# Small bias loads moved behind ScalarE's first split of x, and the dummy products at the start of TensorE's program cut into three parts

## The chip, the cores and the metric

The program runs on all 8 cores of one Trainium2 chip. Each core takes one eighth of the 64 graphs (8 graphs of 128 rows by 384 columns) and its own copy of all the weights; the cores exchange nothing. The metric is the device time of the slowest core in microseconds (us). A core has five engines with one instruction stream each: TensorE (PE; its weight loads are shown as PEld), VectorE (DVE), ScalarE (ACT), GpSimd (POOL) and SyncE (SP). They meet only through semaphores. Here SP and ACT issue DMA transfers; such an issue takes its place in the stream of the engine that issues it.

## The reference

Four blocks follow one another. Each adds a graph network's output to x and normalises the rows.

```
x = _layernorm(x + _L0_gnn_ref(x, adj, Wq, bq, Wk, bk, Wv, bv, beta))   # 12 heads, scores + beta*adj, masked by adj
x = _layernorm(x + _L1_gnn_ref(x, adj, Wl, bl, Ws, bs, Wr, br, ...))    # two layers of attention over the graph
x = _layernorm(x + _L2_gnn_ref(x, adj, adj, Wq, Wk, Wv, bv, Wo, bo))    # 12 heads, adj as an additive bias
x = _layernorm(x + _L3_gnn_ref(x, adj, W_left, W_right, W_lin, ...))    # two layers, left and right scores
```

The change lies in the first microseconds of the first block, where q = x Wq + bq, k = x Wk + bk and v = x Wv + bv are made, and scores = (q kT)/sqrt(32) + beta*adj.

## The kernel before, in words

A core works on pairs of graphs (k = 0 to 3 in the blocks 0 and 1, k = 4 to 7 in the blocks 2 and 3; g = 0 or 1 within a pair). The order of the work is written out by hand, as a list of calls for each engine; nothing is scheduled at run time. Products with weights are made in three passes (lines 103 to 105), since each operand is split into a rounded part ("high", written by ACT) and the rest ("low", written by DVE).

At the start, the following stand in order on each engine:

- SP issues x of graph 0 (line 444), the first third of Wq (441), x of graph 1, the other two thirds of Wq, Wk (429), adj of the first pair, Wv, and then rows and x of the other graphs.
- ACT issues three small loads (`load_small_rows`, lines 1164 to 1166): q_bias and k_bias (128x3 numbers each) and beta, one number copied into 128 partitions. All three count on one semaphore, `small_rows_loaded`. Then it rounds the transposed x of graph 0 and of graph 1 (`x_high`, 1188) and the thirds of Wq (`split_first_high`, 1171).
- PE makes 20 dummy products of a tile of zeros (`warm_up`, line 758) in two parts of 6 and 14, transposes x of graph 0 and of graph 1 (`transpose_x`, 543) and goes on to the products with Wq (`project_q`, from line 103). The first of those waits for the low parts of both graphs and of the first third of Wq.
- DVE fills the tile of zeros and then calls

```
    scale_biases()          # waits for small_rows_loaded >= 48, that is for all three small loads
    x_low(0, 0)
    x_low(0, 1)
    split_first_low(0)
```

`scale_biases` (1711, 1712) makes -beta and the scaled q_bias. A DVE instruction that waits holds everything behind it in DVE's list. The first user of its results on ACT is `q_out(0, 0)`, behind the first products, and on POOL `edges(0)`.

Of the kernel before, what the change touches and what calls it, by code (L numbers as in the profile page):

```python
# [91 lines left out]
def row(vec, n=D):  # L92

    return vec.rearrange("(o n) -> o n", o=1).broadcast_to([P, n])
# [226 lines left out]
def bank_x(k, g):  # L321
    return X_BANKS[k // PAIRS][g]

def bank_q(k, m):
    return Q_BANKS[k // PAIRS][m // 2]
# [22 lines left out]
def bank_u(k, s, g):  # L349
    return SCORE_BANKS[k // PAIRS][kind(k, s)][g]  # L350
# [167 lines left out]
    sp.wait_ge(core.out_stored, 16 * 2 * PAIRS)  # L518

WARM_UPS = 6, 14
IDENTITY_READY, CONSTS = 3, 8

def tensor_program(pe, core):
# [8 lines left out]
    def transpose_x(k, g):  # L534
        if k < PAIRS:
            pe.wait_ge(core.x_loaded[g if k == 0 else 2], 16)
        else:

            pe.wait_ge(core.x_ready, 2 * k + g + 1)
        bank = bank_x(k, g)  # L540
        banks.claim(bank, core.xT_low_ready, 2 * k + g + 1)
        for c in range(CH):
            mm = pe.transpose(ps[:, bank, c * P:(c + 1) * P], core.x[:, 2 * (k % PAIRS) + g, c * P:(c + 1) * P], ident[:, :])
        mm.then_inc(core.xT_done, 1)

    def project(k, m, matrix, bank, done, ready):
        if matrix > 0:
            weights.need(matrix)
        if m == 0:
            pe.wait_ge(core.xT_low_ready, 2 * k + 2)  # L550
        if m != 1:
            banks.claim(bank, ready, 3 * k + (2 if m == 0 else 3))
        wh, wl = weight_of(matrix)
        cols = slice(m * P, (m + 1) * P)
        at = (m % 2) * 2 * P
        first = matrix == 0 and m == 0
        mm = split_matmul(pe, ps[:, bank, at:at + 2 * P], [
            (wh[:, c, cols], wl[:, c, cols], core.xT_high[:, c, :], core.xT_low[:, c, :]) for c in range(CH)],
            (lambda c: pe.wait_ge(core.first_low_split, c + 1)) if first else None)
        if m != 0:  # L560
            mm.then_inc(done, 1)

    def project_q(k, m):
        project(k, m, L0_Q if k < PAIRS else L2_Q, bank_q(k, m), core.q_done, core.q_ready)
# [188 lines left out]
    def warm_up(part):  # L753

        if part == 0:
            pe.wait_ge(core.warm_ready, 1)
        for _ in range(WARM_UPS[part]):
            pe.matmul(ps[:, bank_u(0, 0, 0), 0:P], core.probs[:, 0, 0, :], core.probs[:, 0, 0, :], start=True, stop=True)
# [2 lines left out]
    pe.wait_ge(core.consts, IDENTITY_READY)  # L761

    warm_up(1)
    transpose_x(0, 0)
    transpose_x(0, 1)
    project_q(0, 0)
    project_q(0, 1)
    project_q(0, 2)
# [389 lines left out]
def scalar_program(act, core, a):  # L1159
    ps = core.psum  # L1160

    def load_small_rows():

        act.dma_start(core.q_bias[:, :], a["L0_gnn_bq"]).then_inc(core.small_rows_loaded, 16)
        act.dma_start(core.k_bias[:, :], a["L0_gnn_bk"]).then_inc(core.small_rows_loaded, 16)
        act.dma_start(core.beta[:, :], row(a["L0_gnn_beta"], 1)).then_inc(core.small_rows_loaded, 16)
# [14 lines left out]
    def x_high(k, g):  # L1181
        act.wait_ge(core.xT_done, 2 * k + g + 1)
        if k > 0 and g == GA:

            act.wait_ge(core.q_done, 2 * k)
            act.wait_ge(core.k_done, 2 * k)
            act.wait_ge(core.v_done, 2 * k)
        act.activation(core.xT_high[:, :, g * P:(g + 1) * P],
                       ps[:, bank_x(k, g), 0:D].rearrange("p (c t) -> p c t", c=CH), ACT.Copy).then_inc(core.xT_high_ready, 1)
# [144 lines left out]
                       bias=core.ln_shift[:, s, g:g + 1]).then_inc(core.centred[s], 1)  # L1334

    load_small_rows()
    x_high(0, 0)
    x_high(0, 1)
    split_first_high(0)  # L1340
    split_first_high(1)
# [1654 lines left out]
def build_program(nc, shapes):  # L2996
    a = {name: nc.dram_tensor(f"in_{name}_dram", shape, F32, kind="ExternalInput").ap() for name, shape in shapes.items()}
    out = nc.dram_tensor("out_0_dram", shapes["x"], F32, kind="ExternalOutput").ap()
    with ExitStack() as ctx:
        core = Core(nc, ctx)  # L3000
        with nc.Block() as block:
            @block.sync
            def _(sp):
                load_and_store(sp, core, a, out)

            @block.gpsimd
            def _(pool):
                gpsimd_program(pool, core)

            @block.scalar  # L3010
            def _(act):
                scalar_program(act, core, a)

            @block.vector
            def _(dve):
                vector_program(dve, core)

            @block.tensor
            def _(pe):
                tensor_program(pe, core)  # L3020
# [29 lines left out]
```

## Time and profile before

| | us |
|---|---|
| median of 3 runs | 408.5 |
| the three runs | 407.92, 408.5, 459.06 |
| profiled execution, its time | 409.13 |
| profiled execution, span of the slowest core (core 1) | 407.4 |
| spans of the 8 cores | 403.3 to 407.4 |
| PE busy in that span | 388.0 (95%) |

The profile is of one execution of its own; the span runs from a core's first instruction to its last, so 1.73 us of the profiled execution's 409.13 lie outside it. All rows are of core 1 unless another core is named, and all times of rows are from the start of the span of the core they belong to.
### The profile page before, as it was taken

To read this page: it belongs to the slowest core of one execution; us is meant where nothing else is said; L and a number is where in the kernel's file an instruction comes from. 1 tells how busy PE (TensorE), PEld (TensorE's weight loads), DVE (VectorE), ACT (ScalarE), POOL (GpSimd) and SP (SyncE) were. 2 spreads that over 40 slices of the span, in tenths; PEclk is the share of its full clock that TensorE was granted. 3 is DMA by queue.
4 is the path that set the end of the run, shared out by engine and by line. 5 is a ranking of instruction groups with operands and counts; after the bars stand their busy time and mean duration, and the time that the engine had idled before them with its cause. 6 is when DMAs were issued, how large, how long until landed. Compare 5 with 4: busy or idle time off the path is not lost. (4 is left out here: it accounts for less than half of the span.)

```text
span 407.4 us, 9388 instructions; the slowest of 8 cores (403.3 to 407.4 us)
## 1 busy us (share of the span) xinstructions
PE 388.0 (95%) x3192; PEld 358.7 (88%) x3192; DVE 290.7 (71%) x1069; ACT 232.3 (57%) x721; POOL 201.4 (49%) x303
## 2 busy tenths in 40 slices
PE   7899999999999999999999999999999999999980
PEld 7889998889998899899988899998999999999860
DVE  0564768558678768887999888968764746467786
ACT  1568986785722734231728888858774353444452
POOL 2400250741355644756476673360873462476786
PEclk9899999999999999999999999999999999999996
DMA  5991034002200000401006112112000000000012
GB/s 153 269 241 51 2 90 147 7 1 60 87 30 2 3 0 2 116 2 58 2 2 117 21 42 83 37 59 60 2 2 2 3 10 2 14 2 18 4 55 82
DMA packets 15215, 19.74 MB, mean 48 GB/s; under 512 B 1344, under 2 KB 15168, under 8 KB 15168
## 3 DMA queue, kind: packets, MB, share of 16 engines
q1 hardware_dynamic: 14736, 19.14, 17.0%
q8 instruction: 26, 0.43, 0.4%
q14 instruction: 21, 0.17, 0.1%
q10 hardware_dynamic: 432, 0.00, 0.1%
HBM read 17.57 MB, written 1.57 MB: 47 GB/s over the span
## 5 line engine op out<-in xcount | busy, mean ns | idle before, releaser
L1216 ACT ACTIVATE probs<-scores,neg_max 128x128 f32<-128x128 f32 x192 | 74.4, 393 | 13.0 <-DVE neg_max L1754 12.6
L103 PE MATMUL psum<-high,hT_low 128*128 128x384 f32 x192 | 69.8, 364 | 0.0
L104 PE MATMUL psum<-low,hT_high 128*128 128x384 f32 x192 | 64.9, 338 | 0.0
L105 PE MATMUL psum<-high,hT_high 128*128 128x384 f32 x192 | 64.8, 337 | 0.0
L1754 DVE CUSTOM_DVE_ANT_0 scores<-psum,edge_bias 128x128 f32<-128x128 f32 x192 | 43.0, 285 | 7.5 <-issue 4.3
L103 PE MATMUL psum<-xT_high,low 128*128 128x256 f32 x144 | 42.9, 298 | 2.1 <-DVE low L1698 1.7
L103 PE MATMUL psum<-hT_high,low 128*128 128x256 f32 x144 | 41.8, 290 | 0.6 <-DVE hT_low L1928 0.6
L2764 POOL TENSOR_TENSOR z<-z,gain 128x384 f32<-128x384 f32 x28 | 28.6, 1023 | 26.7 <-DVE z L1922 17.2
L105 PE MATMUL psum<-xT_high,high 128*128 128x256 f32 x144 | 40.9, 284 | 0.0
L1247 ACT ACTIVATE x<-y,y_shift,y_rstd 128x384 f32<-128x384 f32 x30 | 21.1, 705 | 34.8 <-POOL y_shift L2737 34.6
L104 PE MATMUL psum<-xT_low,high 128*128 128x256 f32 x144 | 40.9, 284 | 0.0
L105 PE MATMUL psum<-hT_high,high 128*128 128x256 f32 x144 | 40.6, 282 | 0.0
L104 PE MATMUL psum<-hT_low,high 128*128 128x256 f32 x144 | 40.5, 281 | 0.0
L2730 POOL TENSOR_TENSOR y_vareps<-y_meanvar,ln_eps 128x1 f32<-128x1 f32 x32 | 10.3, 321 | 61.1 <-DVE y_meanvar L1832 61.0
L103 PEld LDWEIGHTS psum<-high,hT_low 128*128 128x128 f32 x192 | 36.2, 188 | 2.2 <-issue 0.7
L104 PEld LDWEIGHTS psum<-low,hT_high 128*128 128x128 f32 x192 | 36.2, 189 | 1.1
L1216 ACT ACTIVATION_READ_ACCUMULATOR probs<-scores,neg_max 128x1 f32 x192 | 36.9, 192 | 0.0
L105 PEld LDWEIGHTS psum<-high,hT_high 128*128 128x128 f32 x192 | 36.0, 188 | 0.0
L2711 POOL TENSOR_TENSOR probs<-probs,row_scale 128x512 f32<-128x512 f32 x24 | 24.6, 1040 | 22.5 <-DVE row_scale L1774 22.5
L1896 DVE TENSOR_TENSOR linear<-psum,bias 128x384 f32<-128x384 f32 x48 | 26.2, 548 | 11.1 <-PE psum L105 8.3
L103 PEld LDWEIGHTS psum<-xT_high,low 128*128 128x128 f32 x144 | 27.8, 193 | 3.7 <-DVE xT_low L1718 2.5
L1224 ACT ACTIVATE probs<-psum 128x512 f32<-128x512 f32 x48 | 26.6, 592 | 7.3 <-PE psum L602 7.2
(151 smaller groups left out, 1116.5 us busy)
## 6 DMA issues: line engine op xcount, KB each, us to landing
out_dram<-x SPq DMA_DIRECT2D x8, 192.0 KB, 1.9
x<-in_x_dram SPq DMA_DIRECT2D x1, 1152.0 KB, 14.2
raw<-in_L_gnn_WlT_dram SPq DMA_DIRECT2D x2, 576.0 KB, 8.1
raw<-in_L_gnn_WsT_dram SPq DMA_DIRECT2D x2, 576.0 KB, 6.1
raw<-in_L_gnn_WrT_dram SPq DMA_DIRECT2D x2, 576.0 KB, 5.4
raw<-in_L_gnn_W_leftT_dram SPq DMA_DIRECT2D x2, 576.0 KB, 4.5
raw<-in_L_gnn_W_rightT_dram SPq DMA_DIRECT2D x2, 576.0 KB, 5.2
raw<-in_L_gnn_W_linT_dram SPq DMA_DIRECT2D x2, 576.0 KB, 4.6
```

The source lines that it names most:

```text
L103: pe.matmul(out, sl, mh, start=(i == 0), stop=False)
L104: pe.matmul(out, sh, ml, start=False, stop=False)
L105: last = pe.matmul(out, sh, mh, start=False, stop=(i == n - 1))
L1216: ins = act.activation(core.probs[:, g, pos, :], core.scores[:, g, pos, :], ACT.Exp, scale=-1.0, bias=core.neg_max[:, g, pos:pos + 1], acc ...
L1224: act.activation(core.probs[:, g, 4 * b:4 * b + 4, :].rearrange("p h q -> p (h q)"), ps[:, b, :], ACT.Copy).then_inc(core.pT_ready, 1)
L1247: act.activation(core.x[:, j % (2 * PAIRS), :], y_place(core, j), ACT.Identity, scale=core.y_rstd[:, g:g + 1], bias=core.y_shift[:, g:g + ...
L1754: dve.tensor_tensor_reduce(out=core.scores[:, g, pos, :], in0=ps[:, i, c * P:(c + 1) * P], in1=core.edge_bias[:, g, :], op0=ALU.add, op1=A ...
L1896: dve.tensor_tensor(core.linear[:, s, r, :], ps[:, bank_linear(k, s, g, r), 0:D], core.bias[:, s, r, :], ALU.add).then_inc(core.l1_lin_rea ...
L2711: pool.tensor_tensor(four, four, spread(core.row_scale[:, g, 4 * b:4 * b + 4], [P, 4, P]), ALU.mult).then_inc(core.probs_scaled, 1)
L2730: chain.done(pool.tensor_tensor(core.y_vareps[:, one], core.y_meanvar[:, g, 1:2], core.ln_eps[:, 0:1], ALU.add), ("vareps", j))
L2764: chain.done(pool.tensor_tensor(core.z[:, s, g, :], core.z[:, s, g, :], core.gain[:, s, :], ALU.mult), ("gain", k, s, g))
```

## The change

The three small loads stand behind ACT's first `x_high` now, so their issue waits, as that does, until PE has transposed graph 0. The dummy products become 6, 3 and 8 (17 in place of 20): 6 at the start, 3 behind the transposes of graph 0, 8 behind those of graph 1. DVE's list is the same.

```
-WARM_UPS = 6, 14
+WARM_UPS = 6, 3, 8
...
     pe.wait_ge(core.consts, IDENTITY_READY)
 
 
+    transpose_x(0, 0)
     warm_up(1)
-    transpose_x(0, 0)
     transpose_x(0, 1)
+    warm_up(2)
     project_q(0, 0)
...
+    x_high(0, 0)
     load_small_rows()
-    x_high(0, 0)
     x_high(0, 1)
     split_first_high(0)
```

On PE, at the very start of its program, the piece of the difference is this (line 758 is a dummy product, 543 a transpose, 103 and 104 the first products with Wq):

```order
-L758 MATMUL psum<-probs 128x128 x20
-L543 MATMUL psum<-ident,x 128x128 x6
+L758 MATMUL psum<-probs 128x128 x6
+L543 MATMUL psum<-ident,x 128x128 x3
+L758 MATMUL psum<-probs 128x128 x3
+L543 MATMUL psum<-ident,x 128x128 x3
+L758 MATMUL psum<-probs 128x128 x8
 L103 MATMUL psum<-xT_high,low 128x256
```

The transposes of graph 0 moved ahead of 14 dummy products; 8 dummy products now stand between the last transposes and the first product with Wq.

On ACT, at the start of its program, the order before is this (1164 to 1166 are the small loads, 1188 the rounding of x, 1171 that of the first third of Wq):

```order
L1164 DMA q_bias<-in_L_gnn_bq_dram 128x3
L1165 DMA k_bias<-in_L_gnn_bk_dram 128x3
L1166 DMA beta<-in_L_gnn_beta_dram 128x1
L1188 ACT_TABLE_LOAD
L1188 ACTIVATE xT_high<-psum 128x3x128 [waits xT_done] x2
L1171 ACTIVATE high<-raw 128x384 [waits first_loaded_0]
```

and with the change it is this (the lines are one further down):

```order
L1189 ACT_TABLE_LOAD
L1189 ACTIVATE xT_high<-psum 128x3x128 [waits xT_done]
L1165 DMA q_bias<-in_L_gnn_bq_dram 128x3
L1166 DMA k_bias<-in_L_gnn_bk_dram 128x3
L1167 DMA beta<-in_L_gnn_beta_dram 128x1
L1189 ACTIVATE xT_high<-psum 128x3x128 [waits xT_done]
L1172 ACTIVATE high<-raw 128x384 [waits first_loaded_0]
```

The three issues moved behind the first instruction that waits for `xT_done`, and ahead of the second; DVE's first instruction behind its fill still waits for the last of the three.

## Rows read from the trace of the kernel before

**Rows 1.** The page: the span, and busy time, share and instructions of PE.

```profile
span 407.4 us, 9388 instructions; the slowest of 8 cores (403.3 to 407.4 us)
PE 388.0 (95%) x3192; PEld 358.7 (88%) x3192; DVE 290.7 (71%) x1069; ACT 232.3 (57%) x721; POOL 201.4 (49%) x303
```

**Rows 2.** PE's waits from 9 us on: what, for whom, total, times, longest.

```profile
PE psum L103 <- DVE low L1698: 1.7, 1, 1.7
PE psum L543 <- DMA x<-in_x_dram: 1.3, 1, 1.3
PE psum L591 <- DVE neg_max L1754: 1.2, 2, 0.7
```

**Rows 3.** Spans and mean granted clock of cores 1 and 2.

```profile
core 1: 407.4 us, clock 0.986
core 2: 403.3 us, clock 0.990
```

**Rows 4.** Core 1 in order of time, 0 to 13 us: ACT, PE and DVE.

```profile
0.79 0.41 ACTq L1164 DMA_DIRECT2D q_bias<-in_L_gnn_bq_dram  x1
...
1.11 7.42 PE L758 MATMUL psum<-probs 128*128 128x128 f32 x40 [1.11 <-DVE probs L2024]
...
1.71 0.45 ACTq L1166 DMA_DIRECT2D beta<-in_L_gnn_beta_dram  x1
...
8.36 0.49 PE L543 MATMUL psum<-ident,x 128*128 128x128 f32 x3
...
8.89 0.49 ACT L1188 ACTIVATE xT_high<-psum 128x384 fp32r<-128x384 f32 x1 [5.42 <-PE psum L543]
...
10.27 0.15 DVE L1711 TENSOR_SCALAR minus_beta<-beta 128x1 f32<-128x1 f32 x1 [9.22 <-DMA beta<-in_L_gnn_beta_dram]
...
10.41 0.55 DVE L1718 TENSOR_TENSOR xT_low<-psum,xT_high 128x384 fp32r<-128x384 f32 x1
...
11.23 0.56 DVE L1718 TENSOR_TENSOR xT_low<-psum,xT_high 128x384 fp32r<-128x384 f32 x1 [0.27 <-ACT xT_high L1188]
...
12.40 0.36 PE L103 MATMUL psum<-xT_high,low 128*128 128x256 f32 x1 [1.73 <-DVE low L1698]
```

**Rows 5.** DMA issues of core 1, first and third in turn: KB, us to landing.

```profile
x<-in_x_dram SPq DMA_DIRECT2D x1, 192.0 KB, 3.2
q_bias<-in_L_gnn_bq_dram ACTq DMA_DIRECT2D x1, 1.5 KB, 3.3
...
x<-in_x_dram SPq DMA_DIRECT2D x1, 192.0 KB, 8.4
beta<-in_L_gnn_beta_dram ACTq DMA_DIRECT2D x1, 0.5 KB, 8.5
```

**Rows 6.** Order of time again: core 0, core 5, and two rows of core 2.

```profile
6.86 0.15 DVE L1711 TENSOR_SCALAR minus_beta<-beta 128x1 f32<-128x1 f32 x1 [5.81 <-DMA beta<-in_L_gnn_beta_dram]
...
8.47 0.15 DVE L1711 TENSOR_SCALAR minus_beta<-beta 128x1 f32<-128x1 f32 x1 [7.41 <-DMA beta<-in_L_gnn_beta_dram]
...
8.96 1.02 DVE L1718 TENSOR_TENSOR xT_low<-psum,xT_high 128x384 fp32r<-128x384 f32 x2 [0.60 <-ACT xT_high L1188]
...
10.59 0.36 PE L103 MATMUL psum<-xT_high,low 128*128 128x256 f32 x1 [1.87 <-DVE low L1698]
```

**Rows 7.** Stretches of core 1: window, engines' busy time (instructions), PEclk, DMA share, GB/s.

```profile
2.00:4.00 2.00, 2.00 (x11) 2.00 (x11) 0.00 (x0) 1.28 (x1) 1.15 (x9) 1.00 0.94 212
4.00:6.00 2.00, 2.00 (x12) 2.00 (x11) 0.00 (x0) 0.00 (x0) 0.00 (x0) 1.00 0.42 85
...
12.00:14.00 2.00, 1.60 (x11) 1.58 (x12) 1.19 (x3) 0.99 (x3) 0.00 (x0) 0.90 0.96 301
14.00:16.00 2.00, 2.00 (x11) 2.00 (x11) 1.36 (x1) 0.60 (x1) 1.31 (x1) 0.50 1.05 349
16.00:18.00 2.00, 2.00 (x15) 2.00 (x15) 0.76 (x1) 1.95 (x4) 1.84 (x3) 0.75 0.78 206
```

**Rows 8.** The same view of core 2, one stretch.

```profile
14.00:16.00 2.00, 2.00 (x19) 2.00 (x18) 1.37 (x1) 1.20 (x4) 0.30 (x1) 1.00 0.80 211
```

**Rows 9.** An issue of SP on core 1 behind six others.

```profile
4.11 3.20 SPq L429 DMA_DIRECT2D linear<-in_L_gnn_Wv_dram  x1
```

More of the change, by code:

```diff
@@ L518, in load_and_store @@
     sp.wait_ge(core.out_stored, 16 * 2 * PAIRS)
-WARM_UPS = 6, 14
+WARM_UPS = 6, 3, 8
 IDENTITY_READY, CONSTS = 3, 8
@@ L761, in tensor_program @@
     pe.wait_ge(core.consts, IDENTITY_READY)
+    transpose_x(0, 0)
     warm_up(1)
-    transpose_x(0, 0)
     transpose_x(0, 1)
+    warm_up(2)
     project_q(0, 0)
@@ L1334, in normalise3 @@
                        bias=core.ln_shift[:, s, g:g + 1]).then_inc(core.centred[s], 1)
+    x_high(0, 0)
     load_small_rows()
-    x_high(0, 0)
     x_high(0, 1)
```

## The prediction

> **What bounds the kernel now.** I read the page first: PE is busy for 388.0 of the 407.4 us of the slowest core's span [rows 1]. Then PE's waits from 9 us on: the two longest, 1.7 us for the low part of Wq and 1.3 us for x of graph 1, lie at the start, and the next, in two pieces, has 1.2 us [rows 2]. So behind its first product with Wq, PE runs nearly without a gap, and a start that is later by 1 us ends later by about 1 us. The cores show it: core 1 makes that product at 12.40 us [rows 4] and core 2 at 10.59 [rows 6], 1.8 us apart, and their spans are 407.4 and 403.3, 4.1 us apart [rows 3]. The other 2.3 us are in part the clock. Core 1 ran from 13.5 to 16.9 us at 1.2 GHz: its granted clock was 0.90, 0.50 and 0.75 in three stretches of 2 us, which is 2 x (0.10 + 0.50 + 0.25) = 1.7 us of full clock lost, with 11 PE records in a stretch where core 2, at 1.00, has 19 [rows 7, 8]. Ahead of the fall core 1's PE had made only three transposes between 8.9 and 12.4 us.
>
> What ends last ahead of the first product with Wq? On core 1, in order of time [rows 4]: the DVE waits 9.22 us for beta, until 10.27; then come two x_low of 0.55 us, the first third of Wq's low part, and the product. x of graph 1 lands at 1.70 + 8.4 = 10.1, beta at 1.71 + 8.5 = 10.2 [rows 5]. On core 2 the DVE waits 0.60 us for ACT, at 8.96, so there beta had landed a little ahead of its need [rows 6]. Before the change beta is thus a gate with little or no slack, although it was issued at 1.71 us.
>
> **The change part by part.** *Transposes of graph 0 forward.* x of graph 0 lands at 0.79 + 3.2 = 4.0 us [rows 5], yet its transposes run at 8.36, behind 40 passes of dummies that take 7.42 us [rows 4]. Now they stand behind 12 passes. From 2 to 4 us PE made 11 passes in 2.00 us [rows 7], 0.18 each, so 12 end at 1.11 + 2.2 = 3.3 and x sets the start, 4.0. From the first transpose to ACT's x_high it took 0.53 us at the fast pace [rows 4]; at half pace it would be 1.06, and I take 0.8. ACT passes its first x_high at T = 4.8 us (bounds 3.3 + 0.5 = 3.8 and 4.0 + 1.1 = 5.1). By itself this saves nothing: both graphs' low parts are needed.
>
> *Three small loads later.* ACT issues them from T instead of 0.79, so 4.0 us later. Removed from the first microseconds are packets that share the engines with x and Wq: while beta and x of graph 1 were under way the engines moved 85 GB/s, after 212 [rows 7]. x of graph 1 should so land sooner, at 5 to 7 us in place of 10.1 on core 1; the bounds are the 3.2 us of the first x (4.9) and no change (10.1). Queued behind the three issues on ACT (0.41 and 0.45 us each, 1.4 us in all, until 6.2) is only x_high of graph 1, which is covered by that landing and the transposes behind it.
>
> *What DVE does.* Its list is unchanged: scale_biases first, x_low and Wq's low parts behind it. So all of them, and PE behind them, wait for beta. From ACT's first issue to DVE's release it was 6.86 - 0.79 = 6.1 us on core 0, the shortest, and 10.27 - 0.79 = 9.5 on core 1, the longest; core 5, the latest of the other seven, took 7.7 [rows 4, 6]. The same three loads will have the same packets, with SP's loads of Wq, Wk, adj and Wv still in the same engines, so I keep this duration. I take 7.7, as the slowest of eight cores counts and core 1's value is one in eight. Nothing excludes less: q_bias alone landed 3.3 us after its issue [rows 5], and 0.92 us of issues and 3.3 would be 4.2.
>
> The Trainium skill, "DMA: Bandwidth & Descriptors", in "Rules for kernel authors", says to issue a DMA early, compute meanwhile and wait on its semaphore late, so that the fixed cost overlaps. It speaks against this part: the same 7.7 us would stand at the same place, but 4.0 us of them have no work beside them any more. The trace agrees as far as beta's 8.5 us, issued at 1.71, were just covered.
>
> *Behind beta.* From DVE's release to the first product it was 12.40 - 10.27 = 2.13 us on core 1, of which 0.27 was a wait for ACT that goes [rows 4]; 1.9 remain. First product with Wq: 4.8 + 7.7 + 1.9 = 14.4 us, against 12.40.
>
> *Dummies in three parts.* Three fewer, and none on the path: the 3 behind the first transposes take 6 x 0.18 = 1.1 us, the 8 behind the second 16 x 0.18 = 2.9 us at the slow pace. With x of graph 1 at 5 to 7 us they end at about 9 to 10.5, while PE waits until 14.4; their cover is DVE's wait. If that wait went, they would themselves hold the first product until about 9. They do not bridge the 4 to 5 us that follow. Core 1 shows what a gap of that length does: its clock fell soon after the products began. I expect the low clock on all cores, also those, as core 2, that had 1.00. For the slowest core that is no new cost: its 1.7 us were lost before too. Bounds: 0 more, or 1.7 back where the clock holds.
>
> **The sum.** 14.4 - 12.4 = +2.0 us on the profiled execution's 409.13: 411.1, I say 411.0. That execution stands 0.6 over the median of the runs, 408.5, and core 1's late landing is a part of that; the start that I forecast does not depend on it, so I do not subtract the 0.6. With the bounds of T and of beta: 3.8 + 6.1 + 1.9 = 11.8 us, 408.5 in all; 5.1 + 9.5 + 1.9 = 16.5 us, 413.2.
>
> **Rivals.** *Small loads land fast, so the change wins (0.2).* If beta's slow landing came from sharing the first rush with x, then later it may take 4.2 us: 4.8 + 4.2 + 1.9 = 10.9 us, which is 1.5 sooner than 12.4: 407.6, and 405.9 if the clock holds too, since PE then idles under 2 us behind the 8 dummies. It decides at beta landing by 12.4 - 1.9 = 10.5 us. For it: first x and q_bias landed within 0.1 us of each other, as did second x and beta [rows 5]. Against it: SP's loads of Wk, Wv and the other graphs fill the same engines then, and a load of 0.5 KB that drags the engines to 85 GB/s is slow by its own packets.
>
> The Trainium skill, same page, "Issuing engines are not separate DMA queues", says that loads issued by ACT and SP run on the same 16 engines and interleave. By that rule beta, issued later, meets Wk and Wv instead of x and is no faster; by that rule too, x of graph 1 gains. The paired landings on core 1 (10.1 and 10.2 us) agree.
>
> *It comes out even (0.13).* Beta lands near 10.5 to 11 us on the slowest core; x's gain and beta's loss cancel: 408.5 to 409.5.
>
> *ACT's issues stall (0.15).* SP's seventh issue took 3.20 us where the first ones took about 0.4 [rows 9]: behind a full list an issue is held. If ACT's first issue at 4.8 meets the same, beta and x_high of graph 1 move by up to 2.8 us more: 413.8. For it: the time is the same, 4.1 to 7.3. Against it: ACT's own list is empty then.
>
> **How the numbers follow.** The forecast has 0.52, the rivals 0.2, 0.13 and 0.15. The predicted time is the forecast's 411.0. The range 407.8 to 413.5 holds the forecast within its bounds, the even case, and the slower half of the fast case's start with the faster half of the stalled one; about 0.1 is left out on either side. Two per cent, about what a measurement of this kernel can tell from no change, is 8.2 us, and no case but a stalled one with two slow clocks comes near: faster 0.01, same 0.96, slower 0.03.
>
> **What would show it.** Right: DVE's row of minus_beta starts at 10.5 to 14 us with a wait for beta; x_high of graph 0 at 4 to 5 us, the three issues behind it; x of graph 1 landed by 7; PE idle from about 9 to 14 and the granted clock 0.50 then. Wrong: DVE's row ahead of 10.5, or the first product with Wq led by ACT or by x. The prediction falls with beta's duration; if beta takes less than 5.7 us from ACT's first issue, the sign turns.

## The result, and the profile after

The change is slower: 416.7 us in the median, against 408.2 for the kernel before in the same comparison, a ratio of 1.0224 (95%: 1.0203 to 1.0244). The forecast was 411.0, range 407.8 to 413.5. The ratio compares only executions in the faster of two states that both kernels show (in the slower one some cores run at a lower granted clock), while the medians hold all of them. The direction was forecast, the size was not: the loss, 9.1 us by the ratio, is more than four times the 2.0 us of the sum. The prediction gave 0.03 to a loss of over two per cent, which is what came.

The page of the changed kernel (span and PE), then two of the spans by core:

```profile
span 415.2 us, 9377 instructions; the slowest of 8 cores (411.8 to 415.2 us)
PE 386.6 (93%) x3186; PEld 357.8 (86%) x3186; DVE 291.0 (70%) x1069; ACT 232.6 (56%) x721; POOL 199.8 (48%) x303
...
core 1: 411.8 us, clock 0.978
...
core 5: 415.2 us, clock 0.974
```

These answer to [rows 1, 3]. PE is busy for 1.4 us less than before and its span is 7.8 us longer, so the time went into PE's idling. All eight cores' spans became longer. The profiled execution took 417.0 us; before it was 409.13.

PE's longest wait on core 5 (what, for whom, total, times, longest), which answers to [rows 2]:

```profile
PE psum L103 <- DVE low L1699: 13.0, 1, 13.0
...
PE psum L591 <- DVE neg_max L1755: 0.5, 1, 0.5
```

One wait of 13.0 us stands where core 1, the slowest before, had 1.7 and 1.3; over the eight cores it is 9.5 to 13.0 us now. What DVE did until then shows in the order of time on core 5 (start, duration, engine, line, tiles, and in brackets the idle time ahead with what ended it), to be read against [rows 4, 6]:

```profile
4.71 0.49 ACT L1189 ACTIVATE xT_high<-psum 128x384 fp32r<-128x384 f32 x1 [2.63 <-PE psum L543]
4.72 0.38 ACTq L1165 DMA_DIRECT2D q_bias<-in_L_gnn_bq_dram  x1
5.13 0.65 ACTq L1166 DMA_DIRECT2D k_bias<-in_L_gnn_bk_dram  x1
...
5.70 1.95 PE L758 MATMUL psum<-probs 128*128 128x128 f32 x16
5.81 0.63 ACTq L1167 DMA_DIRECT2D beta<-in_L_gnn_beta_dram  x1
...
6.49 0.49 ACT L1189 ACTIVATE xT_high<-psum 128x384 fp32r<-128x384 f32 x1 [1.28 <-PE psum L543]
...
18.91 0.15 DVE L1712 TENSOR_SCALAR minus_beta<-beta 128x1 f32<-128x1 f32 x1 [17.86 <-DMA beta<-in_L_gnn_beta_dram]
...
19.05 1.01 DVE L1719 TENSOR_TENSOR xT_low<-psum,xT_high 128x384 fp32r<-128x384 f32 x2
...
20.68 0.55 PE L103 MATMUL psum<-xT_high,low 128*128 128x256 f32 x1 [13.03 <-DVE low L1699]
```

Both x_high are done by 7 us and the last dummy at 7.65, so everything the first product needs from PE and ACT is there; DVE stands at its first call until beta lands at 18.9. From then it takes 20.68 - 18.91 = 1.77 us to the first product. Over the eight cores minus_beta starts at 15.94 to 18.91 us and the first product with Wq at 17.70 to 20.68, where it was 10.01 to 12.40.

DMA issues of core 5 (KB, us from issue to landing), against [rows 5]:

```profile
raw<-in_L_gnn_Wk_dram SPq DMA_DIRECT2D x1, 576.0 KB, 7.0
linear<-in_L_gnn_Wv_dram SPq DMA_DIRECT2D x1, 576.0 KB, 9.6
x<-in_x_dram SPq DMA_DIRECT2D x2, 192.0 KB, 3.1
...
q_bias<-in_L_gnn_bq_dram ACTq DMA_DIRECT2D x1, 1.5 KB, 7.6
k_bias<-in_L_gnn_bk_dram ACTq DMA_DIRECT2D x1, 1.5 KB, 10.3
beta<-in_L_gnn_beta_dram ACTq DMA_DIRECT2D x1, 0.5 KB, 13.1
```

Over the eight cores q_bias took 2.6 to 3.7 us before and takes 6.2 to 7.6 now; beta's 0.5 KB took 5.1 to 8.5 and takes 10.4 to 13.1. x of graph 1, which shares a line with x of graph 0 here, gained: the median of the two was 3.9 to 5.8 us before and is 3.1 to 3.9 now.

The granted clock, core 5 in stretches (window, engines' busy time with instructions, PEclk, DMA share, GB/s), against [rows 7]:

```profile
4.00:6.00 2.00, 2.00 (x16) 2.00 (x15) 0.00 (x0) 0.49 (x1) 0.00 (x0) 1.00 0.70 189
...
12.00:14.00 2.00, 0.00 (x0) 0.00 (x0) 0.00 (x0) 0.26 (x1) 0.00 (x0) 0.50 1.08 91
...
20.00:22.00 2.00, 1.32 (x6) 1.35 (x7) 2.00 (x5) 0.00 (x0) 1.91 (x2) 0.50 0.97 250
22.00:24.00 2.00, 2.00 (x11) 2.00 (x10) 2.00 (x2) 0.00 (x0) 0.29 (x1) 0.50 1.03 119
24.00:26.00 2.00, 2.00 (x13) 2.00 (x13) 0.77 (x1) 0.84 (x2) 0.00 (x0) 0.66 0.90 155
```

PE idles from 7.65 us on; from 12 us on its granted clock is 0.50 (1.2 GHz), and the first products run at it until about 25. PE's work behind 20.68 loses 1.32 x 0.5 + 2 x 0.5 + 2 x 0.34 = 2.3 us of full clock, where core 1 lost 1.7 before.

So the account closes, from core 1 of the one execution to core 5 of the other: 409.13 + (20.68 - 12.40) + (2.3 - 1.7) - (1.2 - 0.5), the last being PE's shorter wait for neg_max, is 417.3; measured were 417.0.

### The profile page after: what moved, and what is told of

It is laid out like the page before. It is cut to its first block and busy times, and to the rows that moved or that the text cites. A ratio compares the mean times of both kernels' runs of the same rounds, so it can differ in the third digit from the quotient of the medians.

```text
span 415.2 us, 9377 instructions; the slowest of 8 cores (411.8 to 415.2 us)
## 1 busy us (share of the span) xinstructions
PE 386.6 (93%) x3186; PEld 357.8 (86%) x3186; DVE 291.0 (70%) x1069; ACT 232.6 (56%) x721; POOL 199.8 (48%) x303
## 5 line engine op out<-in xcount | busy, mean ns | idle before, releaser
L1217 ACT ACTIVATE probs<-scores,neg_max 128x128 f32<-128x128 f32 x192 | 74.4, 393 | 13.2 <-DVE neg_max L1755 12.8
L103 PE MATMUL psum<-xT_high,low 128*128 128x256 f32 x144 | 43.1, 299 | 13.4 <-DVE low L1699 13.0
L1897 DVE TENSOR_TENSOR linear<-psum,bias 128x384 f32<-128x384 f32 x48 | 26.2, 547 | 11.2 <-PE psum L105 8.5
```

The lines of the kernel that those rows point to most:

```text
L103: pe.matmul(out, sl, mh, start=(i == 0), stop=False)
L1217: ins = act.activation(core.probs[:, g, pos, :], core.scores[:, g, pos, :], ACT.Exp, scale=-1.0, bias=core.neg_max[:, g, pos:pos + 1], acc ...
L1897: dve.tensor_tensor(core.linear[:, s, r, :], ps[:, bank_linear(k, s, g, r), 0:D], core.bias[:, s, r, :], ALU.add).then_inc(core.l1_lin_rea ...
```

## The experiments

Each comparison has its own runs of the kernel before on the same chip (medians 408.2 to 410.0), so the ratios are to be compared, not the medians. "Issue to release" is the time from ACT's first small issue to the start of minus_beta: 6.1 to 9.5 us over the eight cores of before (three of them in [rows 4, 6]), 11.4 to 14.2 over those of the changed kernel.

### Which part of the change costs the time

**The changed kernel with DVE's wait moved behind its splits.**

```
-    scale_biases()
     x_low(0, 0)
...
     split_low(2)
+    scale_biases()
```

> The changed kernel with scale_biases moved behind split_low(2) in DVE's list, so that x_low and Wq's low parts no longer stand behind the wait for beta; nothing else differs. Theory (the late loads cost their time because DVE's first wait holds the low parts): the first product with Wq starts at about 9 us in place of 17.7 to 20.7, PE makes its 54 products for q and k without a wait and stops once, ahead of project_v, until beta has landed at 16 to 19 us and q_out has run; about 407 to 409 us, 8 to 9 under the changed kernel. Rival (something else in the late start, the clock or the dummy products, holds PE): the first product stays behind 14 us and the time above 413.

Measured: 410.6 us, ratio 1.0032 (1.0001 to 1.0063). Core 1 in order of time:

```profile
8.48 0.36 PE L103 MATMUL psum<-xT_high,low 128*128 128x256 f32 x1 [0.55 <-DVE low L1699]
...
17.67 0.15 DVE L1712 TENSOR_SCALAR minus_beta<-beta 128x1 f32<-128x1 f32 x1 [1.81 <-DMA beta<-in_L_gnn_beta_dram]
```

PE's longest wait on that core:

```profile
PE psum L103 <- ACT qT L1201: 2.9, 1, 2.9
```

beta is as late as in the changed kernel, 17.3 to 18.2 us over the cores, but the first product comes at 8.5 to 10.7. About 8 of the changed kernel's 9 us of loss go. So the loss hangs on the place of DVE's wait, not on the late load as such. What is left is the next thing in line: PE waits 1.3 to 3.0 us ahead of the products with Wv, since ACT's qT needs the scaled q_bias, which is made behind minus_beta. That puts the time 1.6 us above the theory's 409.

The Trainium skill, "DMA: Bandwidth & Descriptors", "Rules for kernel authors", asks for an early issue and a late wait. This run beside the changed kernel agrees with the second half of it: a wait that moved from the front of DVE's list to behind its splits took the ratio from 1.0224 to 1.0032, with the issue unchanged.

**The dummies alone** (the changed kernel's PE list, before's order on ACT). The cut is against before.

```
-WARM_UPS = 6, 14
+WARM_UPS = 6, 3, 8
...
+    transpose_x(0, 0)
     warm_up(1)
-    transpose_x(0, 0)
     transpose_x(0, 1)
+    warm_up(2)
```

> The kernel before with only the dummy products in three parts (6, 3, 8); the small loads stay first on ACT. Theory: harmless, since x of graph 1 and beta still land at 6.6 to 10.2 us and set the start; 407 to 409.5 us, the same as before within 0.3%. Rival (the dummies' new places cost, by holding the products back or by letting the clock fall): the low clock on all eight cores and 409.5 to 411 us.

Measured: 408.75 us, ratio 0.9995 (0.9972 to 1.0017). Core 1, order of time:

```profile
8.56 0.90 PE L543 MATMUL psum<-ident,x 128*128 128x128 f32 x3 [2.33 <-DMA x<-in_x_dram]
...
9.83 0.15 DVE L1712 TENSOR_SCALAR minus_beta<-beta 128x1 f32<-128x1 f32 x1 [8.78 <-DMA beta<-in_L_gnn_beta_dram]
```

The dummies in three parts show neither a cost nor a gain. ACT's first x_high comes at 4.7 to 5.2 us, about as in the changed kernel, but x of graph 1 and beta still arrive late (8.6 and 9.8 us on core 1), and they decide.

**The issues alone** (before's dummies; the cut is against before).

```
+    x_high(0, 0)
     load_small_rows()
-    x_high(0, 0)
```

> The kernel before with only the issues of the small loads moved behind the first x_high; dummies 6 and 14 as before, so graph 0 is transposed at 7 to 8.5 us and the three issues start at about 8 to 9. Theory (the loss is the loads' lateness): beta lands about 3.5 us later still than in the changed kernel, at 19 to 23 us, first product 21 to 25, time 419 to 421. Rival (the loss needs the dummies' move as well): within 2 us of before.

Measured: 421.6 us, ratio 1.0286 (1.0230 to 1.0342), at least as bad as the whole change; the two intervals just overlap. With all dummies ahead, ACT reaches the issues at 7.7 to 9.0 us, and minus_beta starts at 17.0 to 23.8, 8.5 to 15.2 us later. So the moved issues carry the loss, and the dummies' new place lets ACT issue sooner, which seems to take a part of it back. Here ACT's issues also take long themselves, on core 5:

```profile
9.46 2.62 ACTq L1165 DMA_DIRECT2D k_bias<-in_L_gnn_bk_dram  x1
12.11 2.06 ACTq L1166 DMA_DIRECT2D beta<-in_L_gnn_beta_dram  x1
...
22.08 0.15 DVE L1711 TENSOR_SCALAR minus_beta<-beta 128x1 f32<-128x1 f32 x1 [21.03 <-DMA beta<-in_L_gnn_beta_dram]
```

### Why the small loads take so long

**SP holds Wk and all behind it until the small loads have landed** (changed kernel otherwise).

```
+    sp.wait_ge(core.small_rows_loaded, 48)
     load_matrix(1)
     load_adj(0, 0, 2)
```

> The changed kernel, but SP issues Wk and everything behind it only when the three small loads have landed, so that from about 6 us on the small loads have the DMA engines to themselves. Theory (the small loads were slow, 11.4 to 14.2 us from the first issue to DVE's release, because SP's transfers fill the same engines): that duration falls to 4 to 6.5 us, the first product starts at about 11 to 13 us, and the time is 408 to 413 us although Wk, adj, Wv and x come later. Rival (their own packets are slow, whatever runs beside them): still over 9 us, first product behind 15, and with all other loads held back by that long the time is above 418.

Measured: 412.2 us, ratio 1.0077 (1.0042 to 1.0112). Core 5's landings, its DVE in order of time, and PE's longest wait on core 6, the slowest:

```profile
q_bias<-in_L_gnn_bq_dram ACTq DMA_DIRECT2D x1, 1.5 KB, 2.9
k_bias<-in_L_gnn_bk_dram ACTq DMA_DIRECT2D x1, 1.5 KB, 2.7
beta<-in_L_gnn_beta_dram ACTq DMA_DIRECT2D x1, 0.5 KB, 2.6
```
```profile
8.27 0.15 DVE L1713 TENSOR_SCALAR minus_beta<-beta 128x1 f32<-128x1 f32 x1 [7.22 <-DMA beta<-in_L_gnn_beta_dram]
```
```profile
PE psum L103 <- DVE low L1706: 4.0, 1, 4.0
```

The same loads, issued by the same engine at 4.6 to 5.2 us (4.6 to 4.9 in the changed kernel), take 3.5 to 4.8 us from issue to release in place of 11.4 to 14.2. So the duration is made by SP's transfers and not by the loads' own packets. The kernel is still slower than before because the price moved: Wk is issued only at 8 to 10 us, and PE waits up to 4.0 us for its low part.

**SP holds later: behind Wk, and behind Wv.** In the first SP waits ahead of `load_adj(0, 0, 2)`, with Wk (0.59 MB) issued; in the second ahead of `load_v_bias(0)`, with Wk, one adj and Wv (1.31 MB) issued.

```
     load_matrix(1)
+    sp.wait_ge(core.small_rows_loaded, 48)     # first kernel
     load_adj(0, 0, 2)
     load_matrix(2)
+    sp.wait_ge(core.small_rows_loaded, 48)     # second kernel
     load_v_bias(0)
```

> The changed kernel in which SP, having issued Wk, waits until the three small loads have landed before it issues adj, Wv and all that stands behind them. Theory (a small load's landing grows with the bytes that SP has under way): ahead of the small loads there is now 0.58 MB of Wk more than in the version that held Wk too, some 2 us at the 300 GB/s of this stretch; ACT's first issue at 4.7, beta landed 5 to 7 us behind it (that version 3.5 to 4.8, the changed kernel 11.4 to 14.2), first product with Wq at 11.5 to 13.5. Wk is not late any more, Wv may be: 408 to 411, ratio 0.998 to 1.006. Rival (the delay comes only from the long queue of transfers behind adj, such as the rows copied to 128 partitions): as the version that held Wk, 3.5 to 4.8 us. Second rival (any SP transfer in the queue makes it as late as in the changed kernel): 9 us and more, 413 to 415.

> The changed kernel in which SP, having issued Wk, adj of the first pair and Wv (1.28 MB), waits until the three small loads have landed before it issues v_bias (one row copied to 128 partitions) and all that stands behind it. Theory (landing grows with the bytes that SP has under way): 1.28 MB more than in the version that held Wk, 4 to 5 us at 300 GB/s; beta landed 7 to 10 us behind ACT's first issue, first product at 13.5 to 16.5: 411 to 414, ratio 1.006 to 1.014. Rival (the rows copied to 128 partitions and what stands behind them make the delay): 3.5 to 6 us, first product at 10 to 12.5, 408 to 410. Second rival (any transfer at all): 11 us and more, as the changed kernel, 415 to 417.

Measured: 410.9 us, ratio 1.0064 (1.0030 to 1.0097), just above its theory's 1.006, and 412.3, ratio 1.0104 (1.0072 to 1.0137). The first product comes at 11.8 to 13.0 and 14.4 to 15.3 us. Core 5 of the first, DVE in order of time and landings, and then the same two of the second:

```profile
11.24 0.15 DVE L1713 TENSOR_SCALAR minus_beta<-beta 128x1 f32<-128x1 f32 x1 [10.19 <-DMA beta<-in_L_gnn_beta_dram]
```
```profile
raw<-in_L_gnn_Wk_dram SPq DMA_DIRECT2D x1, 576.0 KB, 7.6
...
beta<-in_L_gnn_beta_dram ACTq DMA_DIRECT2D x1, 0.5 KB, 5.5
```
```profile
12.73 0.15 DVE L1713 TENSOR_SCALAR minus_beta<-beta 128x1 f32<-128x1 f32 x1 [11.68 <-DMA beta<-in_L_gnn_beta_dram]
```
```profile
linear<-in_L_gnn_Wv_dram SPq DMA_DIRECT2D x1, 576.0 KB, 8.7
...
beta<-in_L_gnn_beta_dram ACTq DMA_DIRECT2D x1, 0.5 KB, 7.0
```

Issue to release over the eight cores is thus 3.5 to 4.8 us when SP holds Wk and all behind it, 5.3 to 6.4 with Wk, 7.9 to 8.8 with Wk, adj and Wv, and 11.4 to 14.2 with SP's whole list. It grows with what SP has under way, as the theory of both runs had it; neither rival (only the copied rows behind Wv; any transfer at all) fits a rise at every step. Where SP holds, beta lands about with SP's last load: in the first kernel Wk, issued at 3.10, lands at 10.7 and beta at 11.2, in the second Wv at 12.8 and beta at 12.7.

In the changed kernel, where SP holds nothing, the loads land in turn. On core 5 SP's issues of Wk and Wv at 3.10 and 4.10 us land at 10.1 and 13.7, ACT's three at 12.3, 15.4 and 18.9. So ACT's loads don't queue behind SP's list as a whole, yet each lands well behind the one before, 1.7 to 4.6 us over the cores. The Trainium skill, "DMA: Bandwidth & Descriptors", "Queues, rings and completion order", says that a DMA engine takes turns between the queues that have work, packet by packet. The landings of core 5, SP's and ACT's in turn, agree with it; how long one turn lasts no run here measured.

**beta read from 128 neighbouring words in place of one word 128 times** (its values are those of another vector, so the scores differ from the reference's).

```
-        act.dma_start(core.beta[:, :], row(a["L0_gnn_beta"], 1))...
+        act.dma_start(core.beta[:, :], a["L0_gnn_bv"][0:P].rearrange("(p o) -> p o", o=1))...
```

> The changed kernel, with beta's 128 numbers read from 128 neighbouring words (the first 128 of the bias of v) instead of 128 times from one word; beta's values are thereby others and the output is not the reference's. Theory (sharing with SP's transfers, the address does not matter): DVE's release stays at 15.5 to 19 us, the time within 1.5 us of the changed kernel's. Rival (128 reads of one word are what is slow): beta lands at least 3 us sooner and the time falls by 3 us or more.

Measured: 417.0 us, ratio 1.0198 (1.0159 to 1.0238). minus_beta starts at 14.4 to 18.2 us, on core 5 like this:

```profile
18.18 0.15 DVE L1712 TENSOR_SCALAR minus_beta<-beta 128x1 f32<-128x1 f32 x1 [17.13 <-DMA beta<-in_L_gnn_bv_dram]
```

Three cores start minus_beta ahead of the theory's 15.5 us, and issue to release is 9.7 to 13.4 us, 0.9 less in the mean than in the changed kernel. That all partitions read one address is at most a small part of the delay.

### Is there a version without the loss

**Early loads, three parts of dummies, DVE's wait behind the low parts of Wq.** It has the dummies of the change, ACT's order of before, and `scale_biases()` behind `split_first_low(2)`.

> The small loads first on ACT as before, the dummies in three parts as with the change, and scale_biases behind split_first_low(2) on DVE. It tells whether DVE's wait for beta was a bound before the change too. Theory (x of graph 1 lands together with beta, so the wait had almost no price before): first product 8.5 to 11 us, 406.5 to 408.5 us, 0 to 2 under before. Rival (beta held DVE by itself): first product ahead of 8.5 us on most cores and under 406.5.

Measured: 408.7 us, ratio 0.9989 (0.9962 to 1.0017). The ratio stays where it was, so the rival falls. PE waits 1.6 to 2.8 us for x over the cores, on core 5

```profile
PE psum L543 <- DMA x<-in_x_dram: 2.4, 1, 2.4
```

and makes the first product at 9.7 to 11.9 us. So taking DVE's wait for beta out of before's start brings nothing: x, which lands with beta there, is as late.

**SP issues the small loads, behind Wq and ahead of Wk**, with DVE's wait as in the last one.

```
     load_first(2)
+    sp.dma_start(core.q_bias...)   # k_bias, beta likewise
     load_matrix(1)
```

> Dummies in three parts, the three small loads issued by SP behind Wq (ahead of Wk), and scale_biases on DVE behind split_first_low(2). Theory (sharing): within SP's own list the small loads take their turn behind Wq, x of graph 1 lands at about 5 to 6 us without them, the first product starts at 8.5 to 9.5 us, beta lands by 9 to 11; Wk comes about 1 to 2 us later; 406 to 408.5 us. Rival (small packets are slow in any list and hold what stands behind them in the same list): Wk lands 4 us later or more, PE stops ahead of project_k, 409 to 412 us.

Measured: 409.8 us, ratio 1.0024 (1.0003 to 1.0044). Core 5, landings, and PE's longest wait:

```profile
q_bias<-in_L_gnn_bq_dram SPq DMA_DIRECT2D x1, 1.5 KB, 4.2
...
beta<-in_L_gnn_beta_dram SPq DMA_DIRECT2D x1, 0.5 KB, 5.5
```
```profile
PE psum L103 <- DVE low L1701: 2.5, 1, 2.5
```

In SP's own queue, issued ahead of Wk at 3.1 to 4.1 us, the small loads take 4.2 to 6.9 us over the cores; the first product comes at 7.9 to 9.7. Now Wk is late, and PE waits 0.8 to 3.5 us for its low part. So the time misses the theory and lies in the rival's range, though Wk lands only about 2 us later than in the changed kernel and not 4.

**beta alone late, with a semaphore of its own.** q_bias and k_bias are issued first as before, beta behind the first x_high; minus_beta is made behind the low parts of Wq, Wk and Wv; the dummies are those of the change.

```
     load_small_rows()       # q_bias, k_bias
     x_high(0, 0)
+    load_beta()
...
     split_low(2)
+    negate_beta()           # waits for beta_loaded
```

> Dummies in three parts; q_bias and k_bias first on ACT as before; only beta is issued behind the first x_high, on a semaphore of its own, and DVE negates it behind split_low(2), ahead of k_out, so that no low part waits for it. Theory: without beta in the first rush x of graph 1 lands at 5.5 to 7 us and the first product starts at 8.5 to 10 us; beta lands at 11 to 16 us, and its use (the masked edges on POOL, 3 to 4.5 us, ahead of the first maxima at 19 us or later) is just covered: 406 to 408 us. Rival (beta gates again, at k_out or at the edges): PE waits 1 us or more behind the first scores, 408.5 to 411 us.

Measured: 407.3 us, ratio 0.9972 (0.9942 to 1.0003). Core 5, DVE in order of time, and beta's landing:

```profile
17.42 0.15 DVE L1722 TENSOR_SCALAR minus_beta<-beta 128x1 f32<-128x1 f32 x1
```
```profile
beta<-in_L_gnn_beta_dram ACTq DMA_DIRECT2D x1, 0.5 KB, 8.6
```

beta, alone in ACT's queue at that moment, takes 7.7 to 9.1 us (10.4 to 13.1 as the third of three in the changed kernel). It lands at 12.6 to 13.9 us, and minus_beta starts at 15.9 to 17.6, on no core with a wait in its row. The first product comes at 8.6 to 9.4 us on seven cores and at 11.2 on core 4. Seven spans are 402.2 to 403.9; core 0 has 407.8: PE waits 2.9 us there for Wk's low part, and its granted clock is 0.50 from 16 to 20 us. This is the fastest kernel of the study in the ratio, but its interval still touches 1, so a gain is not shown.

**The same with before's dummies, and with beta behind the second x_high.**

> The kernel before with beta alone moved: q_bias and k_bias are issued first by ACT as before, beta behind the first rounding of x on a semaphore of its own, and minus_beta is made behind the low parts of Wq and Wk. The dummies stay 6 and 14 ahead of the transposes of graph 0, so that rounding ends near 9.4 us and beta is issued there. Theory (a late load costs only what waits for it): beta lands 7 to 9 us later, near 17 to 18; minus_beta about 18 to 19; DVE's next work, the output of k, is needed only after that, so at most 1 us is lost. x of graph 1 no longer shares the first microseconds with beta and lands by 6 to 7 us, so the first product with Wq, behind transposes at 8.4 to 9.4, comes at 11 to 11.5: 408 to 410, ratio 0.998 to 1.003. Rival (the dummies in three parts are what makes the version with late beta no slower): ratio as that version's 0.997 plus 1 to 2 us of transposes behind dummies, 409 to 411.

> The dummies in three parts, q_bias and k_bias first on ACT, beta issued behind the second rounding of x (about 7 us in place of 4.8), minus_beta behind the low parts of Wq and Wk. Theory (beta takes 7 to 9 us whenever it meets SP's loads): beta lands at 15 to 16.5 us, minus_beta at 16 to 18 as before this move or up to 1 us later; x of graph 1 lands no sooner than with beta behind the first rounding, since it landed ahead of beta's packets there. First product 8.5 to 9.5: 406.5 to 408.5, ratio 0.994 to 1.000. Rival (beta's packets still hold up Wk and x of graph 1 when issued at 4.8): PE's waits for the low part of Wk and for x fall by 0.5 to 1 us, ratio 0.990 to 0.995.

Measured: 409.3 us, ratio 1.0022 (0.9997 to 1.0047), and 408.1, ratio 1.0004 (0.9976 to 1.0032). In the first, beta is issued at 8.2 to 9.1, takes 9.7 to 12.7 us, and minus_beta starts at 18.1 to 21.9. The expectation that this costs at most 1 us missed: minus_beta stands ahead of kT on DVE, and core 1's PE waits for that.

```profile
beta<-in_L_gnn_beta_dram ACTq DMA_DIRECT2D x1, 0.5 KB, 12.7
...
PE psum L592 <- DVE kT L1737: 3.8, 1, 3.8
```

The time lies within both its theory and its rival, so what the dummies' place brings beside a late beta is not told apart. In the second, PE still waits 0.5 to 2.0 us for x on every core and 0.4 to 2.1 for Wk's low part on five, and the ratio is not the 0.990 to 0.995 of the rival (beta's packets hold up Wk and x), which falls; it is a little above what the theory gave, and on cores 2 and 7 PE waits 1.3 us for kT behind a minus_beta at 18.7.

## Why the prediction was wrong, point by point

- **T, ACT's first x_high: 4.8 us forecast, 4.71 on core 5** (4.55 to 4.86 over the cores). Right, though put together otherwise: the 12 passes took 2.93 us, not 2.2, and so ended about when x of graph 0 landed (4.0 us by [rows 5]).
- **x of graph 1 sooner: right.** The second x_high comes at 6.4 to 7.5 us. From 4 to 6 us the DMA engines moved 152 to 210 GB/s over the cores, where it was 75 to 185 (85 on core 1 [rows 7]).
- **DVE's list unchanged, so all wait for beta: right.** It is the mechanism, and the run with DVE's wait moved shows it.
- **ACT's first issue to DVE's release, 7.7 us: this step failed.** It measured 14.2 on core 5 and 11.4 to 14.2 over the cores; the bounds of 6.1 and 9.5 did not reach. The step kept the duration since "the same three loads will have the same packets, with SP's loads of Wq, Wk, adj and Wv still in the same engines". The packets are the same; what SP has under way is not. At 0.79 us ACT's loads ran beside the first issues of SP; at 4.7 us SP had issued nine loads on core 5 and went on. The runs in which SP holds show the dependence: 3.5 to 4.8, 5.3 to 6.4, 7.9 to 8.8 and 11.4 to 14.2 us. All rows of before were from one moment, and the cores' spread at that moment was taken for the bounds at another. beta alone in ACT's queue shows the moment too: 7.7 to 9.1 us to landing when issued at 4.7 to 5.1, 9.7 to 12.7 when issued at 8.2 to 9.1. That the loads of ACT and SP share the engines was weighed, but only as "no faster"; the one case with a later beta, the stalled issues, put it 2.8 us later, and no case let the loads themselves take longer.
- **1.9 us from release to the first product: 1.77.** Right.
- **Put together:** 4.72 + 14.19 + 1.77 = 20.68 us. With 14.2 in place of 7.7 and nothing else changed, the prediction's sum gives 4.8 + 14.2 + 1.9 = 20.9 us, and 409.13 + 8.5 = 417.6, against 417.0 measured.
- **The dummies off the path: right** (alone 0.9995). That they bridge nothing was right too: the last ends at 7.65 us on core 5. That without DVE's wait they would hold the first product until about 9 fits the run with that wait moved (8.5 to 10.7).
- **The low clock on all cores: right.** "No new cost for the slowest core" was 0.6 us short, and core 2, which had 1.00 at 14 to 16 us before [rows 8], went from 403.3 to 413.8 us.
- **The rivals.** Fast small loads: not so; it takes SP to hold its own. Their turning point of 5.7 us can't be tested by that, as with 3.5 to 4.8 the time was still longer, through Wk. Stalled issues: ACT's second and third took 0.65 and 0.63 us on core 5 and up to 1.2 over the cores, so a small part here, but 2.6 and 2.1 where ACT issues at 9 us. There ACT's own list held one load, so a list full of loads is not what it takes. The row that this rival goes by was SP's eighth issue and not its seventh: the row of the last two thirds of Wq counts two.
- **The reading of 85 GB/s.** That beta is "slow by its own packets" was an argument against a beta that lands fast. It is not so: while SP holds, the three land in 2.3 to 3.9 us.

## What to carry to other kernels

A load's time to landing belongs to the moment at which it is issued: before moving it, count what the other queues will have under way then, and bound its duration from there rather than from its old rows. A small load that many things wait for is issued first or, if it has to be late, its wait stands behind all work that doesn't need it; with that, the late beta cost 0.3% in place of 2.2%. Holding back the large loads for its sake moves the wait to them.

## What was unexpected of the hardware

- beta's 0.5 KB took 2.6 us to land while SP held its loads and 13.1 while it did not, on the same core (core 5).
- In the changed kernel (core 5) the DMA engines' busy share was 1.08 from 12 to 14 us at 91 GB/s, while SP's and ACT's loads were all under way; from 2 to 4 us before a share of 0.94 went with 212 GB/s [rows 7]. Which packets made it slow stays open; the runs that hold SP at different places show that bytes ahead of the rows copied to all partitions already delay the small loads.
- In the run with the issues alone moved, an issue of ACT took 0.38 us as the first of its queue and the next, at 9.5 us, 2.62, with one load in ACT's own list (core 5).
